# Steps placed ahead across five stage seams, per-tile stores, and one normalisation moved to ScalarE

## The chip, the core and the metric

One core of a Trainium2 chip runs the whole program. The metric is the device time of one execution in microseconds (us). Engines are named TensorE (PE; its weight loads PEld), VectorE (DVE), ScalarE (ACT), GpSimd (POOL) and SyncE (SP, which only issues DMAs here).

## The reference

The input x is 32 x 256 tokens of 128 numbers, 8192 rows. Four residual blocks follow each other, each on the layer-normalised x:

```python
x = x + attn_a(_layernorm(x))   # q,k,v by 128x128 weights; softmax within groups of 16 tokens
x = x + ffn(_layernorm(x))
x = x + attn_b(_layernorm(x))   # qkv by a 128x384 weight, 16 heads of 8 numbers over 256 rows
x = x + ffn(_layernorm(x))      # same weights as the first ffn
```

`ffn` has two parts: a gated MLP of 512 inner numbers (`silu(h Wg) * (h Wu)`, then `Wd`), and a choice of experts: per token and head the 8 best of 128 keys on each of two sides, the 8 best of their sums, a softmax over those, and a weighted sum over rows of two tables of 2048 experts.

## The kernel before

x stays in on-chip memory for the whole program (`x_all`), as 64 tiles of 128 tokens; a pair is two tiles, and there are 32 pairs (`NB`). There are five stages, in this order: attention A (25 to 153 us of the span), the first ffn (to 1106), qkv (to 1201), attention B (to 1788), the second ffn (to 2741), and then the store. Every engine runs its own program of all stages, in order, and meets the others only at semaphores (`wait_ge`, `sem_inc`, `then_inc`); there is no barrier between stages, but each engine's work of a stage stands wholly behind its work of the stage in front.

**Pair stages** (`run_pairs`). Attention A and qkv run over steps k = -3 to NB + 1; a step does one piece for each of several pairs in flight. In both, VectorE takes mean and variance of pair k + 3 (`pair_stats_dve`), GpSimd normalises pair k + 2 into `h2` in four operations (`pair_norm_pool`, L342 to L352; `h2` has two slots), TensorE transposes it (`pair_turn_pe`, L361), ScalarE copies the transpose to `h2_t` (`pair_turn_act`, L370). In qkv TensorE then multiplies it by the 128x384 weight (L508, printed at L271 where every matmul is recorded), VectorE adds the bias (L491), and SyncE stores 384 KB per pair to `qkv_scratch` (L520) from a buffer of two slots; the slot of pair k - 1 comes free in SyncE's step k. The next stage reads `qkv_scratch` back in another layout: 384 KB in pieces of 96 bytes (`load`, L559).

**Attention B** (`run_batches`) runs over steps k = -3 to NB, each with 16 inner steps s. For pair k GpSimd splits the loaded rows into 16-bit parts (`split`, L583 to L600), TensorE turns them, VectorE and ScalarE copy the turned q and k, SyncE writes q into the padded `q_pads` with 4 DMAs (`pad`, L568), TensorE makes scores and VectorE their row maxima (`max_of`, L637); then q is turned once more with the maxima, ScalarE takes the exponentials (L693), and values, transposes and a projection (L801) lead to `add_x` (L663), one pair later. GpSimd clears `q_pads` once, at the end of qkv (L477).

**The ffn** (`run_steps`) runs over tiles. `begin` does tile 0's first steps: statistics (`stats_of`), `norm_of` on GpSimd, `normalise` on ScalarE (L1108), `turn_h`, `copy_ht`, `split_h`, then `sims` on TensorE (a 1-column product L1166 and six 512-column matmuls into `ps_sim`), then `sorted_keys` (eight MAX8) on VectorE. Each step k then has on TensorE six groups of 12 matmuls (`pre_activations`: gate, up, four of the expert table), `spread_weights` of tile k - 1 (L1225), `sims` of tile k + 1 and `outputs` of tile k - 1; on VectorE `choose`, gating, one-hots and `weigh`; on GpSimd `scores_of` and others; on ScalarE a 1-column Silu `sw_last` (L1134, a load of the Silu table in front of it), five Silus (L1121), `normalise` of tile k + 1, the exponentials (L1151, another table load). Each tile's weights go through four DMAs on SyncE (`diag`, L1008), which `spread_weights` waits for.

At the very end SyncE waits for all engines and stores all of x in one DMA (L1294).

## Time and profile before

| what | us |
|---|---|
| median of 3 runs (lowest, highest) | 2755.15 (2752.49, 2755.84) |
| the profiled execution's own time | 2754.39 |
| its span | 2752.6 |
| TensorE matmul busy | 2527.3 |
| VectorE busy | 2183.4 |
| GpSimd busy | 1742.5 |
| ScalarE busy | 1460.8 |

The busy times overlap, so they do not add up to the span. In the profiled execution 1.8 us of the time lie outside the span. The granted TensorE clock is 0.98 of full speed as a mean over the span.

### The profile page before, as it was taken

The numbers are of one execution on the slowest core, as the hardware profiler recorded it, in microseconds if no ns is written. First come the engines' busy times: TensorE is split into PE (matmuls) and PEld (weight loads), VectorE is DVE, ScalarE is ACT, GpSimd is POOL, SyncE is SP. The second block draws the span as 40 slices with busy tenths as digits, with TensorE's granted clock in tenths as the row PEclk, the third lists the DMA queues.
The fourth block names the chain that finished last, engine by engine and source line by source line (L and its number), as shares of the span: only waits on it lengthen the run. The fifth ranks groups of instructions, "written<-read, shape, count | busy, mean of one in ns | idle before, by whom it ended". The sixth has DMA issues, their size and how long they took to land. (4 is left out here: it accounts for less than half of the span.)

```text
span 2752.6 us, 87885 instructions
## 1 busy us (share of the span) xinstructions
PE 2527.3 (92%) x29840; PEld 2118.5 (77%) x29840; DVE 2183.4 (79%) x6379; ACT 1460.8 (53%) x2693; POOL 1742.5 (63%) x2502
## 2 busy tenths in 40 slices
PE   5879999999999998659999999889999999999997
PEld 4769999999999998325555555479999999999996
DVE  5768888888888887557777777478888888888885
ACT  4645555555555554116777777645555555555552
POOL 4558777877787776652222222167877787778774
PEclk9989999999999999979999999989999999999998
DMA  3000000000000000333333333000000000000002
GB/s 126 0 9 20 19 19 16 19 19 19 15 19 19 19 15 21 110 102 61 54 54 54 54 54 54 17 14 19 19 19 17 17 19 19 17 17 19 19 18 75
DMA packets 205555, 89.26 MB, mean 32 GB/s; under 512 B 145456, under 2 KB 187696, under 8 KB 204592
## 3 DMA queue, kind: packets, MB, share of 16 engines
q1 hardware_dynamic: 205488, 88.40, 14.5%
q8 instruction: 38, 0.62, 0.1%
q14 instruction: 29, 0.24, 0.0%
HBM read 21.24 MB, written 16.78 MB: 14 GB/s over the span
## 5 line engine op out<-in xcount | busy, mean ns | idle before, releaser
L271 PE MATMUL ps_g<-diag,onehot 128*128 128x64 f16 x8192 | 523.0, 246 | 24.0 <-PEq L1219 11.6
L271 PEld LDWEIGHTS ps_g<-diag,onehot 128*128 128x128 f16 x8192 | 477.5, 123 | 46.7 <-issue 44.3
L271 PE MATMUL ps_w<-h_parts,w_high 128*128 128x128 f16 x5120 | 485.4, 219 | 26.9 <-PEq L1195 26.9
L1121 ACT ACTIVATE act<-ps_w 128x512 f32<-128x512 f32 x640 | 380.5, 595 | 229.0 <-ACTq L1120 228.7
L271 PEld LDWEIGHTS ps_pv<-up_rows,hid 128*128 128x128 f32 x4096 | 477.0, 192 | 23.4 <-issue 5.9
L271 PE MATMUL ps_pv<-up_rows,hid 128*128 128x128 f32 x4096 | 478.4, 275 | 4.4 <-PEq L1229 4.1
L271 PE MATMUL ps_w<-h_parts,w_low 128*128 128x128 f16 x2560 | 456.9, 219 | 0.0
L637 DVE TENSOR_REDUCE row_max<-ps_sim 128x2 f32<-128x512 f32 x512 | 345.1, 689 | 131.7 <-DVEq L636 126.5
L271 PEld LDWEIGHTS ps_w<-h_parts,w_high 128*128 128x128 f16 x5120 | 393.9, 98 | 59.9 <-issue 48.0
L951 DVE TENSOR_TENSOR hid<-ps_g,act 128x512 f32<-128x512 f32 x512 | 340.5, 684 | 92.1 <-DVEq L946 91.9
L1154 ACT ACTIVATE w_parts_t<-weight_t 128x512 f16<-128x512 f32 x128 | 80.7, 630 | 621.1 <-ACTq L1153 621.1
L913 DVE TENSOR_TENSOR onehot<-key_no,y_pair_t 128x4096 f16<-128x4096 f16 x128 | 401.1, 3134 | 10.3
L1068 POOL TENSOR_TENSOR over<-score,best 128x512 f32<-128x512 f32 x128 | 402.4, 3144 | 0.0
L693 ACT ACTIVATE prob_b<-ps_w 128x512 f32<-128x512 f32 x512 | 300.4, 600 | 155.9 <-ACTq L692 155.6
L1082 POOL TENSOR_TENSOR w_parts_t<-weight_t,w_parts_t 128x512 f16<-128x512 f32 x128 | 148.0, 1156 | 230.4 <-POOLq L1081 225.1
L271 PEld LDWEIGHTS ps_w<-h_parts,w_low 128*128 128x128 f16 x2560 | 250.7, 98 | 0.0
L883 DVE MAX8 top<-ps_sim 128x8 f32<-128x128 f32 x1024 | 212.1, 275 | 14.3 <-DVEq L881 14.3
L271 PE MATMUL ps_w<-q_pads,k_xt 128*128 128x256 f16 x1024 | 196.8, 274 | 24.4 <-PEq L756 21.5
L593 POOL MEMSET q_x<- 128x64 f16 x32 | 4.9, 152 | 323.3 <-POOLq L591 323.3
L271 PE MATMUL ps_sim<-k_xt,q_pads 128*128 128x256 f16 x1024 | 199.5, 278 | 9.9 <-PEq L744 9.3
L1151 ACT ACT_TABLE_LOAD x128 | 164.2, 1283 | 32.0 <-ACTq L1150 32.0
L271 PE MATMUL ps_pv<-up_rows,hid_mlp 128*128 128x128 f32 x1024 | 178.0, 297 | 0.0
(134 smaller groups left out, 4806.6 us busy)
## 6 DMA issues: line engine op xcount, KB each, us to landing
diag<-w_parts_t SPq DMA_DIRECT2D x512, 64.0 KB, 2.0
q_pads<-q_xt SPq DMA_DIRECT2D x256, 64.0 KB, 2.1
qkv_scratch<-qkv_sb SPq DMA_DIRECT2D x32, 384.0 KB, 2.5
rows<-qkv_scratch SPq DMA_DIRECT2D x32, 384.0 KB, 4.5
x_all<-in_x SPq DMA_DIRECT2D x4, 1024.0 KB, 11.7
out_x<-x_all SPq DMA_DIRECT2D x1, 4096.0 KB, 11.1
w_full<-in_down_t SPq DMA_DIRECT2D x1, 1024.0 KB, 6.5
up_rows<-in_up_rows SPq DMA_DIRECT2D x1, 1024.0 KB, 14.3
```

The source lines that it names most:

```text
L271: return pe.matmul(o, l, r, start=start, stop=stop)
L593: pool.memset(q_x[:, p, :, :, NX:NX + 2], 0.0)
L637: dve.tensor_reduce(row_max[:, p % 2, :, hd], ps_sim[:, hd % 2, :].rearrange("p (s r) -> p s r", s=2), AX_X, ALU.max).then_inc(b_smax_free, 1)
L693: eng.activation(prob_b[:, hd % 8, :, :].rearrange("p s r -> p (s r)"), ps_w[:, hd % 2, :], ACT.Exp, scale=SCALE).then_inc(b_prob, 1)
L883: dve.max(top[:, l, :], ps_sim[:, l // 4, (l % 4) * KEYS:(l % 4 + 1) * KEYS])
L913: dve.tensor_tensor(onehot[:, p, :, :].rearrange("p g (k two) -> p g k two", two=2), key_no[:, :].rearrange("p (k two) -> p k two", two=2) ...
L951: dve.tensor_tensor(part(hid[:, :, :]), gb, part(act[:, p, 0:16, :]), ALU.mult).then_inc(g_free, 1)
L1068: pool.tensor_tensor(over[:, :, :, :], score[:, :, :, :], pairs(best[:, :, TOP - 1], False), ALU.subtract)
L1082: pool.tensor_tensor(w_parts_t[:, 1, :, :], weight_t[:, :, :], w_parts_t[:, 0, :, :], ALU.subtract).then_inc(lows_ready, 1)
L1121: return eng.activation(act[:, p, c:c + 4, :].rearrange("p c t -> p (c t)"), ps_w[:, b % 2, :], ACT.Silu)
L1151: eng.activation(shifted_e[:, :], shifted[:, :], ACT.Exp).then_inc(exps_ready, 1)
L1154: eng.activation(w_parts_t[:, 0, :, :], weight_t[:, :, :], ACT.Copy).then_inc(part_ready, 1)
```

## The change

1. **First ffn tile.** `begin` is empty in both ffn stages. Tile 0's statistics, normalisation, transpose (now into `ps_sim` bank 1), copies, `split_h`, the six matmuls of `sims`, `sorted_keys` and `choose` stand in the last steps of attention A and of attention B. The 1-column product (`last_sim`) stays in the ffn, now behind gate and up of step 0.
2. **First pairs of qkv.** Statistics of pairs 0 and 1 and their transposes stand in the first ffn's `end`.
3. **qkv normalisation.** GpSimd only makes the scale and the shift (`pair_rstd_pool`); ScalarE applies them with two activations per pair (`pair_norm_act`).
4. **First batches of attention B.** The loads of pairs 0 to 2 are issued behind the store of pair 28; `q_pads` is cleared in four quarters, and pairs 0 and 1 are split between them.
5. **Store.** In the second ffn every tile of x is stored (64 KB) when it is complete, on SyncE behind the `diag` DMAs.

The functions `stats_of`, `sorted_keys`, `choose`, `norm_of`, `split_h`, `normalise`, `copy_ht`, `turn_h`, `sims`, `split` and `load` move unchanged to an outer level unless shown.

In the helpers (GpSimd, then ScalarE, then TensorE):

```diff
+        def pair_rstd_pool(pool, k, p):
+            if not is_pair(k, 2):
+                return
+            pool.wait_ge(a_mv, 1)
+            pool.sem_inc(a_mv, -1)
+            pool.wait_ge(a_h_free, 1)
+            pool.sem_inc(a_h_free, -1)
+            pool.tensor_scalar(rstd2[:, p, :, 1], mv2[:, p, :, 1], EPS, None, ALU.add)
+            pool.drain()
+            pool.tensor_tensor(rstd2[:, p, :, 0], rstd2[:, p, :, 1], exponents[:, 0:1].to_broadcast([P, 2]), ALU.pow)
+            pool.drain()
+            for half in range(2):
+                i = pool.tensor_scalar(rstd2[:, p, half, 2:3], mv2[:, p, half, 0:1], rstd2[:, p, half, 0:1], -1.0,
+                                       ALU.mult, ALU.mult)
+            i.then_inc(a_rstd, 1)
+            pool.drain().then_inc(a_mv_free, 1)
...
+        def pair_norm_act(eng, k, p):
+            if not is_pair(k, 2):
+                return
+            eng.wait_ge(a_rstd, 1)
+            eng.sem_inc(a_rstd, -1)
+            for half in range(2):
+                i = eng.activation(h2[:, p, half, :], x2(k + 2, half), ACT.Identity, scale=rstd2[:, p, half, 0:1],
+                                   bias=rstd2[:, p, half, 2:3])
+            i.then_inc(a_h, 1)
...
+        def last_sim(pe, p):
+            pe.wait_ge(ht_ready, 1)
+            pe.sem_inc(ht_ready, -1)
+            mm(pe, ps_t[:, P:P + 1], h_t[:, p, :], last_down[:, :]).then_inc(last_done, 1)
+        def sims(pe, p, with_last=True):
+            if with_last:
+                last_sim(pe, p)
```

Attention A: what is hung behind which step on VectorE, ScalarE, TensorE and GpSimd:

```diff
-            run_pairs(dve, step)
+            def first_keys(dve):
+                dve.drain().then_inc(t_free, 1)
+                sorted_keys(dve, 0)
+                choose(dve)
+            run_pairs(dve, step, after={NB - 3: lambda dve: stats_of(dve, 0), NB: first_keys})
...
-            run_pairs(eng, step)
+            run_pairs(eng, step, after={NB - 2: lambda eng: normalise(eng, 0, 0),
+                                        NB - 1: lambda eng: copy_ht(eng, 0, ps_sim[:, 1, :])})
...
-            run_pairs(pe, step)
+            run_pairs(pe, step, after={NB - 1: lambda pe: turn_h(pe, 0, ps_sim[:, 1, :]),
+                                       NB: lambda pe: sims(pe, 0, with_last=False)})
...
+            norm_of(pool)
+            split_h(pool, 0)
```

qkv: GpSimd, VectorE, TensorE, ScalarE, SyncE:

```diff
-            pads = q_pads[:, :, :, :, :, :, :].rearrange("p n a u j s r -> p (n a u j s r)").bitcast(F32)
-            run_pairs(pool, pair_norm_pool)
-            pool.memset(pads, 0.0)
-            pool.drain().then_inc(b_cleared, 1)
+            run_pairs(pool, pair_rstd_pool)
+            for n, parity in ((0, 0), (0, 1), (1, 0), (1, 1)):
+                pads = q_pads[:, n, parity, :, :, :, :].rearrange("p u j s r -> p (u j s r)").bitcast(F32)
+                pool.memset(pads, 0.0)
+                pool.drain().then_inc(b_cleared, 1)
+                if n == 0:
+                    split(pool, parity)
...
+            run_pairs(dve, step, first=-1)
...
+            run_pairs(pe, step, first=0)
...
+                pair_norm_act(eng, k, p)
+                pair_turn_act(eng, k, p)
...
+            def first_loads(sp):
+                for k in range(3):
+                    load(sp, k, k)
+            run_pairs(sp, step, after={NB - 4: first_loads})
```

Attention B: SyncE, GpSimd, VectorE, ScalarE, TensorE:

```diff
+                if at(k, -1, 0):
+                    sp.wait_ge(b_cleared, k + 2)
                 if is_pair(k, 1):
                     pad(sp, p + 1, q_xt, q_pad, b_qt_copied, b_padded)
+                if at(k, 0):
+                    sp.wait_ge(b_cleared, 4)
                 if is_pair(k):
                     pad(sp, p, q_xt2, q_pad2, b_qt2_copied, b_padded2)
-                if is_pair(k, 3):
+                if is_pair(k, 3) and not at(k, -3, -2, -1):
...
+                if is_pair(k, 2) and not at(k, -2, -1):
                     split(pool, (p + 2) % 4)
+                if at(k, NB - 1):
+                    norm_of(pool)
                 if is_pair(k):
                     split_v(pool, p)
                 if is_pair(k, -1):
                     add_bias(pool, k - 1)
+                if at(k, NB - 1):
+                    split_h(pool, 0)
...
+                    if s == 0 and at(k, NB - 1):
+                        stats_of(dve, 0)
                     if s == 6 and is_pair(k, -1):
                         normalise_ctx(dve)
+                    if s == 7 and at(k, NB):
+                        choose(dve)
                     if s == 11 and is_pair(k, -1):
                         add_x(dve, k - 1)
                     if s == 12 and is_pair(k, 3):
                         copy_qt(dve, p + 3)
+                    if s == 13 and at(k, NB - 1):
+                        sorted_keys(dve, 0)
...
+                    if s == 1 and at(k, NB - 1):
+                        normalise(eng, 0, 0)
+                    if s == 10 and at(k, NB - 1):
+                        copy_ht(eng, 0, ps_sim[:, 1, :])
...
+                    if s == 9 and at(k, NB - 1):
+                        pe.wait_ge(b_smax_free, 2)
+                        turn_h(pe, 0, ps_sim[:, 1, :])
+                    if s == 14 and at(k, NB - 1):
+                        sims(pe, 0, with_last=False)
```

The ffn: VectorE (two places), SyncE, TensorE (two places), and the end on SyncE:

```diff
+                if part == 2 and not at(k, 0, 1):
+                    dve.sem_inc(x_done, 1)
...
+                if part == 1:
+                    for k in (-3, -2):
+                        pair_stats_dve(dve, k, k % 2)
                 gate_experts(dve, 1, (0, 1, 2, 3))
+                if part == 2:
+                    dve.sem_inc(x_done, 1)
                 add_output(dve, NT - 1)
+                if part == 2:
+                    dve.drain().then_inc(x_done, 1)
...
+                if part == 2 and not at(k, 0, 1):
+                    if not at(k, 2):
+                        sp.wait_ge(stored, 16)
+                        sp.sem_inc(stored, -16)
+                    store(sp, k - 2)
+            def store(sp, k):
+                sp.wait_ge(x_done, 1)
+                sp.sem_inc(x_done, -1)
+                sp.dma_start(out[:, bass.ts(k, D)], xt(k)).then_inc(stored, 16)
+            def end(sp):
+                if part == 2:
+                    store(sp, NT - 2)
+                    store(sp, NT - 1)
...
+                if at(k, 0) and part in BEGUN_AHEAD:
+                    if part == 1:
+                        pe.wait_ge(t_free, 1)
+                    last_sim(pe, p)
...
+                if part == 1:
+                    pe.wait_ge(sim_free, 1)
+                    for k in (-2, -1):
+                        pair_turn_pe(pe, k, k % 2)
                 outputs(pe, 1)
...
-            sp.dma_start(out, x[:, :]).then_inc(stored, 16)
-            sp.wait_ge(stored, 16)
+            sp.wait_ge(stored, 16 * 3)
```

Three places of the instruction order. In them ps_w, ps_g, ps_sim and ps_pv are accumulation banks, h_parts is the split tile, up_rows and hid belong to the ffn's output.

TensorE at the end of attention A, before: the last two pairs' probabilities are transposed and multiplied, then the ffn begins.

```order
47 L271 MATMUL ps_g<-qk_a 128x128 x2
48 L459 MATMUL ps_g<-ident,prob 128x128 x2
49 L271 MATMUL ps_pv<-v_a,prob_t 128x128 x2
50 L459 MATMUL ps_g<-ident,prob 128x128 x2
51 L271 MATMUL ps_pv<-v_a,prob_t 128x128 x2
52 L1161 MATMUL ps_pv<-ident,h 128x128
53 L271 MATMUL ps_pv<-last_down,h_t 128x1
54 L271 MATMUL ps_sim<-w_high,h_parts 128x512 x2
```

The same place now:

```order
47 L482 MATMUL ps_sim<-ident,h 128x128
48 L274 MATMUL ps_g<-qk_a 128x128 x2
49 L598 MATMUL ps_g<-ident,prob 128x128 x2
50 L274 MATMUL ps_pv<-v_a,prob_t 128x128 x2
51 L274 MATMUL ps_sim<-w_high,h_parts 128x512 x2
52 L274 MATMUL ps_sim<-w_low,h_parts 128x512
53 L274 MATMUL ps_sim<-w_high,h_parts 128x512 x2
54 L274 MATMUL ps_sim<-w_low,h_parts 128x512
55 L598 MATMUL ps_g<-ident,prob 128x128 x2
56 L274 MATMUL ps_pv<-v_a,prob_t 128x128 x2
```

The tile's transpose and its six 512-column matmuls now stand in front of the last pair's two steps; row 57 on is the ffn's gate.

SyncE from the end of qkv into attention B, before:

```order
38 L520 DMA qkv_scratch<-qkv_sb 128x2x384 x4
39 L559 DMA rows<-qkv_scratch 128x32x24 x2
40 L568 DMA q_pads<-q_xt 32x4x256 x4
41 L559 DMA rows<-qkv_scratch 128x32x24
42 L568 DMA q_pads<-q_xt 32x4x256 x8
43 L559 DMA rows<-qkv_scratch 128x32x24
```

and now:

```order
38 L696 DMA qkv_scratch<-qkv_sb 128x2x384
39 L688 DMA rows<-qkv_scratch 128x32x24 x3
40 L696 DMA qkv_scratch<-qkv_sb 128x2x384 x3
41 L737 DMA q_pads<-q_xt 32x4x256 x12
42 L688 DMA rows<-qkv_scratch 128x32x24
```

Three loads moved in front of the last three stores.

TensorE at the end of the first ffn, before:

```order
534 L271 MATMUL ps_pv<-up_rows,hid 128x128 x16
535 L361 MATMUL ps_sim<-ident,h 128x128 x4
536 L271 MATMUL ps_w<-qkv_t,h_t 128x384 x2
537 L361 MATMUL ps_sim<-ident,h 128x128 x2
```

and now:

```order
534 L399 MATMUL ps_sim<-ident,h 128x128 x4
535 L274 MATMUL ps_pv<-up_rows,hid 128x128 x16
536 L274 MATMUL ps_w<-qkv_t,h_t 128x384 x2
537 L399 MATMUL ps_sim<-ident,h 128x128 x2
```

The transposes of pairs 0 and 1 moved in front of the ffn's last 16 output products.

## Rows read from the trace of the kernel before

**Rows 1.** The page, part 1, busy time: us, share of the span, instructions.

```profile
PE 2527.3 (92%) x29840; PEld 2118.5 (77%) x29840; DVE 2183.4 (79%) x6379; ACT 1460.8 (53%) x2693; POOL 1742.5 (63%) x2502
```

**Rows 2.** Timeline of TensorE from attention A into the ffn: start, length, instruction, [idle before].

```profile
150.50 1.19 PE L271 MATMUL ps_pv<-v_a,prob_t 128*128 128x128 f32 x4 [0.66 <-PEq L464]
...
156.91 0.56 PE L271 MATMUL ps_pv<-last_down,h_t 128*128 128x1 f32 x2 [0.72 <-PEq L1165]
...
158.09 1.01 PE L271 MATMUL ps_sim<-w_high,h_parts 128*128 128x512 f16 x2 [0.62 <-PEq L1171]
...
160.61 0.42 PE L271 MATMUL ps_w<-h_parts,w_high 128*128 128x128 f16 x2
```

**Rows 3.** Timeline of ScalarE in the first ffn step of the first ffn.

```profile
162.22 0.60 ACT L1121 ACTIVATE act<-ps_w 128x512 f32<-128x512 f32 x1 [3.08 <-ACTq L1120]
...
169.81 1.28 ACT L1151 ACT_TABLE_LOAD   x1 [2.29 <-ACTq L1150]
```

**Rows 4.** Window at the first seam: length, busy us by engine, PEclk, DMA share, GB/s.

```profile
147.00:161.00 14.00, 6.64 (x26) 3.66 (x25) 3.29 (x12) 4.04 (x11) 2.03 (x5) 0.59 0.01 2
```

**Rows 5.** Timeline of TensorE (two rows) and ScalarE from attention B into the ffn.

```profile
1785.69 1.19 PE L271 MATMUL ps_g<-out_t,ctx_t 128*128 128x128 f32 x4 [0.66 <-PEq L798]
...
1795.38 0.42 PE L271 MATMUL ps_w<-h_parts,w_high 128*128 128x128 f16 x2
...
1804.60 1.28 ACT L1151 ACT_TABLE_LOAD   x1 [2.20 <-ACTq L1150]
```

**Rows 6.** The same windows view for the last full batch of attention B.

```profile
1765.00:1780.00 15.00, 13.20 (x130) 5.32 (x122) 1.27 (x4) 12.05 (x26) 0.00 (x0) 1.00 0.01 1
```

**Rows 7.** Timeline of TensorE from the first ffn into qkv.

```profile
1101.85 3.81 PE L271 MATMUL ps_pv<-up_rows,hid 128*128 128x128 f32 x32 [1.03 <-PEq L1229]
...
1116.33 2.69 PE L271 MATMUL ps_w<-qkv_t,h_t 128*128 128x384 f32 x4
```

**Rows 8.** Timeline of GpSimd, then VectorE, ScalarE and TensorE, in the qkv loop.

```profile
1153.23 0.61 POOL L350 TENSOR_TENSOR h<-x_all,mv 128x256 f32<-128x256 f32 x1 [0.34 <-POOLq L348]
1154.02 0.61 POOL L352 TENSOR_TENSOR h<-h,rstd 128x256 f32<-128x256 f32 x1 [0.18 <-POOLq L341]
...
1155.24 0.49 DVE L331 BATCH_NORM_STATS2 stats<-x_all 128x6 f32 x2 [0.35 <-DVEq L329]
...
1156.11 1.20 DVE L491 TENSOR_TENSOR qkv_sb<-ps_w,qkv_bias 128x384 f32<-128x384 f32 x2
...
1155.39 0.38 ACT L370 ACTIVATE h_t<-ps_sim 128x256 f32<-128x256 f32 x1 [2.40 <-ACTq L368]
...
1154.78 0.41 PE L361 MATMUL ps_sim<-ident,h 128*128 128x128 f32 x2 [0.59 <-PEq L359]
1155.08 1.53 PE L271 MATMUL ps_w<-qkv_t,h_t 128*128 128x384 f32 x4
```

**Rows 9.** Source view of L1108: ns min/median/max.

```profile
L1108 ACT ACTIVATE h<-x_all,rstd x128: 481/483/495, 155.2 to 2698.1; 128x128 f32 x116, 128x128 f32<-128x128 f32 x12
```

**Rows 10.** Timeline from qkv into attention B: TensorE, SyncE, VectorE.

```profile
1191.44 1.53 PE L271 MATMUL ps_w<-qkv_t,h_t 128*128 128x384 f32 x4
...
1204.01 2.66 SPq L559 DMA_DIRECT2D rows<-qkv_scratch  x1
...
1218.94 1.29 DVE L637 TENSOR_REDUCE row_max<-ps_sim 128x2 f32<-128x512 f32 x2 [5.21 <-DVEq L636]
```

**Rows 11.** The page, part 6, DMA issues: KB each, median us from issue to landing.

```profile
diag<-w_parts_t SPq DMA_DIRECT2D x512, 64.0 KB, 2.0
...
qkv_scratch<-qkv_sb SPq DMA_DIRECT2D x32, 384.0 KB, 2.5
...
out_x<-x_all SPq DMA_DIRECT2D x1, 4096.0 KB, 11.1
```

**Rows 12.** Timeline of a middle step of the second ffn: SyncE, then TensorE.

```profile
1870.75 2.41 SPq L1008 DMA_DIRECT2D diag<-w_parts_t  x4
...
1875.01 1.06 PE L271 MATMUL ps_g<-diag,onehot 128*128 128x64 f16 x16
```

More of the change, by code:

```diff
@@ L294, in run_steps, with at, run_pairs @@
             end(eng)
+        def at(k, *ks):
+            return isinstance(k, int) and k in ks
         NB = NT // 2
         scratch_row = scratch_tok.rearrange("n p (c e) -> (n p c) e", e=24).rearrange("(m r) e -> m r e", r=P)
-        def run_pairs(eng, step):
-            for k in range(-3, 2):
+        NX = 24
+        def run_pairs(eng, step, first=-3, after=None):
+            after = after or {}
+            for k in range(first, 2):
                 step(eng, k, k % 2)
+                after.get(k, lambda e: None)(eng)
             with eng.Fori(0, (NB - 6) // 2) as i:
@@ new lines, in turn_h @@
+        def turn_h(pe, p, bank=ps_t):
+            pe.wait_ge(h_ready, 1)
+            pe.sem_inc(h_ready, -1)
+            pe.transpose(bank[:, 0:P], h[:, p, :], ident[:, :]).then_inc(ht_done, 1)
+        def last_sim(pe, p):
[6 more added lines that the diff above has]
+            pe.wait_ge(sim_free, 1)
+            pe.sem_inc(sim_free, -1)
+            pe.wait_ge(h_parts_ready, 1)
+            pe.sem_inc(h_parts_ready, -1)
+            for b in range(2):
+                s = slice(SIM + 512 * b, SIM + 512 * b + 512)
+                for n, w in enumerate((w_high, w_high, w_low)):
+                    i = mm(pe, ps_sim[:, b, :], h_parts[:, p, n, :], w[:, s], start=n == 0, stop=n == 2)
+            i.then_inc(sim_ready, 1)
@@ L373, in attn_a_dve @@
+        BEGUN_AHEAD = (1, 2,)
         def attn_a_dve(dve):
@@ L976, in step @@
             def step(dve, k, p):
-                choose(dve)
+                if not at(k, 0):
+                    choose(dve)
                 if not at(k, 0, 1):
@@ L1393, in _ @@
             end_phase(pe, 2)
-PHASES = ["attn_a", "ffn", "qkv", "attn_b", "ffn"]
+PHASES = ["attn_a", "ffn1", "qkv", "attn_b", "ffn2"]
 def kernel(**inputs):
```

235 lines of the change are left out of this document (110 added, 125 removed).

## The prediction

> **What bounds the kernel now.** I read the page first: TensorE is busy 92% of the span [rows 1], so little is to be had inside the two ffn stages, and the question is what the seams cost. Then the timeline around each seam, engine by engine, to see what the first instruction of the new stage waits for. From attention A into the ffn TensorE ends its last matmuls at 150.50 + 1.19 = 151.69 and begins the ffn's first useful group (gate) at 160.61: 8.9 us, filled by a chain in which one engine works at a time (statistics, normalisation, transpose, copy, then the six 512-column matmuls from 158.09) [rows 2]. In this stretch its granted clock is 0.59, near the lower of its two levels, 1.2 of 2.4 GHz [rows 4]. From attention B the same chain stands between 1785.69 + 1.19 = 1786.9 and 1795.38 [rows 5]. From the ffn into qkv, pair 1's product comes at 1116.33, though the ffn's output ends at 1101.85 + 3.81 = 1105.7 [rows 7]. From qkv into attention B, 27.5 us lie between the product of pair 28 (1191.44) and the first row maximum (1218.94), and the store at the end lands 11.1 us after its issue, with nothing beside it [rows 10, 11]. Last I read the qkv loop: its period is (1191.44 - 1116.33) / 27 = 2.78 us a pair [rows 7, 10], while TensorE's own work in it is 1.53 + 0.41 [rows 8]. GpSimd sets it: it never waits for another engine there, only for its own drains, and two of its four operations take 0.61 each.
>
> I sum against the profiled execution (2754.4 us), 0.8 below the median of the runs shown.
>
> **Attention A into the ffn: -6.5.** The chain in front of the six matmuls goes into steps in which its engines have gaps, and I cost it at nothing there; if the gaps closed it would be some 0.5 of ScalarE and 0.4 of TensorE per tile moved. The six matmuls I count in full, at the lower clock: 160.61 - 158.09 = 2.5 [rows 2]. They now stand ahead of the last pair's steps, so gate begins at 151.7 + 2.5 = 154.2 instead of 160.6. But what the ffn's first step hands on is the exponentials (they lead to the weights and so to `diag`). Before, their table load began at 169.81, after 2.29 of idling behind the last Silu (which so ended at 167.5), because the scores were late [rows 3]. Now VectorE has sorted and chosen before, so the Silus decide, and they are later in relation to gate: the 1-column product and with it the Silu table load now come behind gate and up. First Silu: 2 x 1.26 for gate and up (each has half the columns of the six matmuls), 0.56 for the product and 0.3 to hand over, 1.28 for the load, in sum 4.7 after gate's start (before: 162.22 - 160.61 = 1.6). From the first Silu to the end of the last it was 5.3, of which about 1 is caught up, since two banks are full by then [rows 2, 3]. So 4.7 + 4.3 = 9.0, and the load of exponentials at 154.2 + 9.1 = 163.3: 6.5 earlier. Bounds: 4.5, nothing caught up and one more microsecond lost in attention A; 10, the matmuls in gaps and the upper clock.
>
> **Attention B into the ffn: -6.8.** The same pieces. In the batch that takes them TensorE is busy 13.2 of 15 us and ScalarE 12.05 [rows 6], so they don't all fit: 1.3 for the matmuls at the upper clock and half of ScalarE's 0.48 + 0.5, together 1.8 longer. Gate starts at 1786.9 + 1.8 = 1788.7, the exponentials' load at +9.1 = 1797.8 instead of 1804.6 [rows 5]. Bounds 4.5 and 9.5. VectorE's share (`sorted_keys`, `choose`) is free: it sits idle there but for 1.27 of 15 us [rows 6].
>
> **The ffn into qkv: -4.5.** Statistics of pairs 0 and 1 are ready early. ScalarE's program is normalise 0, copy 0, normalise 1, so the transpose of pair 1 waits for pair 0's copy, and the ffn's output products queue behind it: 0.61 from transpose to copy, 0.38, then 2 activations (0.40 + 0.48), a hand-over and 0.41 [rows 8, 9] make 2.5, against the 1.03 in which TensorE stood idle there anyway [rows 7]. So this costs 1.5. The last x is then added at 1107.6; pair 2's statistics (0.8), GpSimd (1.7), ScalarE (0.9), TensorE (0.5) and the hand-overs bring pair 1's product to 1111.8, against 1116.33. Bounds 3 and 7.7 (no queueing at all).
>
> **The loop of qkv: -13.0.** GpSimd loses 0.34 + 0.61 + 0.18 + 0.61 of its 2.78 and gains two 1-column operations, shorter than the 0.61 of a wide one: 1.04 + at most 1.2 = 2.2. ScalarE gains 2 x 0.48 and its ring with TensorE becomes transpose to copy 0.61, copy 0.38, two activations 0.88, hand-over 0.1: 2.0. TensorE alone needs 1.9, VectorE 1.20 + 0.49 + some 0.4 for the aggregation and the drains (estimated) = 2.1. A slot of the store's buffer is written (1.2), issued (0.3) and landed (2.5) in turn, two slots: 2.0 [rows 8, 9, 11]. Five rings within 0.3 of each other don't run at the largest, they add waits; I take 2.30. 27 periods x 0.48 = 13.0. Bounds: 2.10 gives 18.4, 2.60 gives 4.9.
>
> **qkv into attention B: -3.8.** The clearing in quarters and the two splits take GpSimd off the path. What stands on it instead is the DMA queue. A load is many pieces of 96 bytes; the second of two held SyncE for 2.66 us [rows 10], which I take as what one costs the DMA engines. From the product of pair 28 on: its store is issued at +2.5, the three loads from +3.2, their data is through at +3.2 + 0.9 + 3 x 2.66 = +12.1, the store of pair 29 behind them lands at +14.4, only then has VectorE a slot for pair 31 (1.2), whose store lands at +18.5, and SyncE reaches the q copies of attention B: 4 issues of 0.6, 2.0 to land [rows 11, 12] and a matmul, +23.7 for the first maximum instead of +27.5. Bounds: 0, and 9.1 if stores pass loads (then the split is on the path, +18.4).
>
> **The last store: -9.0.** 64 KB landed in 2.0, 384 KB to the same kind of memory in 2.5, all of x in 11.1 [rows 11]; I take 2.1. Bounds 8 and 9.1. The 62 stores before it stand behind `diag` in SyncE's order, and VectorE gets one semaphore increment a tile. In the middle of the ffn the fourth `diag` is issued at 1870.75 + 2.41 - 0.6 = 1872.6, lands 2.0 later, and TensorE uses it at 1875.01 [rows 12]: some 0.4 of slack. A delay of 0.02 a tile makes **+1**; bounds 0 and +6.
>
> Sum: -6.5 - 6.8 - 4.5 - 13.0 - 3.8 - 9.0 + 1 = -42.6, and 2754.4 - 42.6 = **2712**. With all terms at their small ends it is 2735, at their large ends 2691.
>
> **Rivals.**
> *The clock stays up at the seams* (chance 0.15). TensorE ran these stretches at 0.59 mean clock because it did next to nothing in them [rows 4]; now it has work in them. Then gate and up cost 0.63 each instead of 1.26 and the six matmuls 1.3 instead of 2.5: some 3 us at either ffn seam, 2706. Against: even filled, attention A's last pairs leave TensorE waiting for probabilities. By the Trainium skill ("TensorE: Matmul & The Clock Gate", Part 1) the throttled state is the default and activity releases it; by that rule the higher clock would come, and 2706 with it.
>
> *One ring of the qkv loop is longer than I see* (0.17), most likely TensorE to ScalarE and back, since ScalarE now does three things a pair in fixed order. At 2.60 the loop gives 4.9: 2720.
>
> *The moved steps cost what they save* (0.08). If attention A and B grow by the whole chain, both ffn terms go to about zero: 2725.
>
> *Slower* (0.02). SyncE's `store` waits for x and for the store before; if that or the small writes hold back the next `diag`, TensorE waits in every tile of the second ffn. The slack is 0.4; with 1.1 us of delay a tile, 0.7 is lost 62 times, 43.4 us, and the gain of 43.6 (without the +1) is gone; from there on it is slower, and at 1.3 it is 2754.4 - 43.6 + 55.8 = 2767. The DMA engines are nearly idle in this stage, which speaks against it. The Trainium skill's page "DMA: Bandwidth & Descriptors" (Bandwidth) speaks against the edit, asking for transfers of 1 MiB and more and calling those under 64 KB dominated by descriptors.
>
> *The loads don't delay the stores* (0.10): qkv into attention B gives 9.1, and 2707.
>
> *The change doesn't do what it says* (0.01): some wait in the last steps of the stages keeps the moved work where it was, and only the store's end differs but for what the loop loses; within 0.2%.
>
> The forecast itself has 0.47, with 2704 to 2722 as its own range. Only the last of these and the slower one do not lie far below the 0.2% (5.5 us) that a measurement of this kernel can tell from no change. For 8 in 10 I go from 2697, which takes in the two gains together with some of a faster loop, to 2728, the slow loop together with half of the lost seams. Faster 0.97, the same 0.01, slower 0.02.
>
> **What would show it.** Gate of the first ffn near 154 and its exponentials' table load near 163; at the other ffn seam both 6 to 7 earlier in relation to the last projection. A qkv period of 2.3, with GpSimd now showing waits. The stores of pairs 29 to 31 landing late, and VectorE idle before the last two bias additions for some 7 us in all. The span ending 2 to 3 us after the last addition to x. I am wrong if the qkv period is above 2.6 or below 2.1, if the second ffn's period per tile grows by over 0.1, or if attention A or B grows by over 4.

## The result, and the profile after

The changed kernel takes **2724.4 us** (median of 4 runs, 2723.4 to 2726.0); the kernel before took 2755.5 beside it (2752.5 to 2756.5). The ratio is 0.9891, with a 95% interval of 0.9879 to 0.9904: 31.1 us faster. The forecast was 2712 within 2697 to 2728, so the sign and the range hold, and the size is 12 us off. The result lies outside the 2704 to 2722 that the forecast gave as its own range. The profiled execution took 2725.3, with a span of 2723.4 (2752.6 before).

The ledger below follows one milestone per stage through both traces. "Late by" is the milestone's time in the changed kernel less its time before; the term is what one row adds to the row above.

| milestone | before | after | late by | term | forecast |
|---|---|---|---|---|---|
| first ffn, step 0: table load of the exponentials | 169.81 | 159.74 | -10.1 | **-10.1** | -6.5 |
| product of pair 1 in qkv | 1116.33 | 1102.15 | -14.2 | **-4.1** | -4.5 |
| product of pair 28 | 1191.44 | 1170.01 | -21.4 | **-7.3** | -13.0 |
| first row maximum of attention B | 1218.94 | 1194.85 | -24.1 | **-2.7** | -3.8 |
| second ffn, step 0: table load | 1804.60 | 1774.13 | -30.5 | **-6.4** | -6.8 |
| second ffn: last output products | 2736.74 | 2717.05 | -19.7 | **+10.8** | +1 |
| end of the span | 2752.6 | 2723.4 | -29.2 | **-9.5** | -9.0 |

Four of the seven terms lie within 1.2 of the forecast. Three don't: attention A's seam, the qkv loop and the second ffn. Most of the experiments are about the last two.

**Attention A into the ffn.** Timeline of TensorE, then ScalarE, as in [rows 2, 3], and the window of [rows 4]:

```profile
148.21 1.06 PE L274 MATMUL ps_sim<-w_high,h_parts 128*128 128x512 f16 x2
...
152.12 0.27 PE L274 MATMUL ps_w<-h_parts,w_high 128*128 128x128 f16 x2
```

```profile
147.00:161.00 14.00, 9.49 (x93) 7.18 (x93) 9.35 (x37) 7.57 (x17) 7.31 (x9) 0.87 0.01 2
```

The six wide matmuls (first row) begin at 148.21, in a gap of attention A: its last products end at 152.28, 0.6 later than before, and gate begins at 152.12. Two of its matmuls take 0.27, where before they took 0.42 [rows 2]: the granted clock of the window is 0.87 instead of 0.59, and gate ran at the upper of the two levels. Both things are the large end of the forecast's bounds.

**The first ffn into qkv.** Timeline of TensorE, to be read against [rows 7]:

```profile
1091.25 0.41 PE L399 MATMUL ps_sim<-ident,h 128*128 128x128 f32 x2
1093.16 0.41 PE L399 MATMUL ps_sim<-ident,h 128*128 128x128 f32 x2 [1.49 <-PEq L397]
1093.40 3.74 PE L274 MATMUL ps_pv<-up_rows,hid 128*128 128x128 f32 x32
...
1102.15 1.13 PE L274 MATMUL ps_w<-qkv_t,h_t 128*128 128x384 f32 x2
```

The output products queue behind pair 1's transposes, which wait 1.49, as forecast.

**The loop of qkv**, one pair: TensorE, ScalarE, GpSimd, then VectorE, to be read against [rows 8]:

```profile
1129.80 0.41 PE L399 MATMUL ps_sim<-ident,h 128*128 128x128 f32 x2 [0.73 <-PEq L397]
1130.46 1.53 PE L274 MATMUL ps_w<-qkv_t,h_t 128*128 128x384 f32 x4 [0.25 <-PEq L671]
...
1131.15 0.88 ACT L389 ACTIVATE h<-x_all,rstd 128x128 f32 x2 [0.36 <-ACTq L387]
...
1131.65 0.23 POOL L373 TENSOR_SCALAR rstd<-mv 128x2 f32<-128x2 f32 x1 [0.72 <-POOLq L372]
```

```profile
1130.56 0.49 DVE L342 BATCH_NORM_STATS2 stats<-x_all 128x6 f32 x2 [0.70 <-DVEq L340]
1131.12 0.25 DVE L345 BATCH_NORM_AGGREGATE mv<-stats 128x2 f32<-128x6 f32 x2
1131.50 1.20 DVE L657 TENSOR_TENSOR qkv_sb<-ps_w,qkv_bias 128x384 f32<-128x384 f32 x2
1133.05 0.49 DVE L342 BATCH_NORM_STATS2 stats<-x_all 128x6 f32 x2 [0.35 <-DVEq L340]
1133.61 0.25 DVE L345 BATCH_NORM_AGGREGATE mv<-stats 128x2 f32<-128x6 f32 x2
1133.89 1.02 DVE L657 TENSOR_TENSOR qkv_sb<-ps_w,qkv_bias 128x384 f32<-128x384 f32 x2
1135.62 0.49 DVE L342 BATCH_NORM_STATS2 stats<-x_all 128x6 f32 x2 [0.70 <-DVEq L340]
```

The period is (1170.01 - 1102.15) / 27 = 2.51, not 2.30. GpSimd, which set it before, now waits 0.72; TensorE and ScalarE wait too. VectorE hardly waits. From its first statistics operation here to the second it is 2.49: 1.94 of operations, some 0.2 of small gaps, and 0.35 for the drain and semaphore instructions ahead of the statistics. From the second to the third it is 2.57: there the loop's branch stands, and 0.70 are idle ahead of the statistics, but the two bias additions take 1.02 and not 1.20. The 1.20 holds a short wait: the pair's product ends at 1131.99 on TensorE (1130.46 + 1.53), and the second addition can't begin before that. So the branch does not come on top of the 2.49; in the pair without it VectorE spends part of the same time on TensorE's product.

**qkv into attention B.** VectorE waits for slots of the store's buffer, because three loads stand ahead of the stores. SyncE, then VectorE:

```profile
1173.02 6.19 SPq L688 DMA_DIRECT2D rows<-qkv_scratch  x3
1179.32 8.11 SPq L696 DMA_DIRECT2D qkv_scratch<-qkv_sb  x3
...
1182.60 1.02 DVE L657 TENSOR_TENSOR qkv_sb<-ps_w,qkv_bias 128x384 f32<-128x384 f32 x2 [8.39 <-DVEq L656]
...
1185.41 0.56 DVE L657 TENSOR_TENSOR qkv_sb<-ps_w,qkv_bias 128x384 f32<-128x384 f32 x1 [1.79 <-DVEq L656]
...
1194.85 1.29 DVE L794 TENSOR_REDUCE row_max<-ps_sim 128x2 f32<-128x512 f32 x2 [5.79 <-DVEq L793]
```

**The second ffn.** One group of the view by lines, over 600 us in the middle of it (busy, mean ns, then idle before), first in the kernel before, then in the changed one:

```profile
L968 DVE SCALAR_TENSOR_TENSOR weight<-over,score_e 128x512 f32<-128x512 f32 x41 | 28.4, 692 | 14.1 <-DVEq L967 14.1
```

```profile
L1105 DVE SCALAR_TENSOR_TENSOR weight<-over,score_e 128x512 f32<-128x512 f32 x41 | 28.4, 693 | 20.1 <-DVEq L1104 20.1
```

This is the weighing operation, in front of which the changed kernel increments `x_done`. Its idle time grew by 6.0 over 41 tiles, 0.15 a tile, which is what the tile grew by: 14.47 before, 14.57 and 14.67 in turn now. And **the end**, the last addition to x:

```profile
2717.18 4.59 SPq L1170 DMA_DIRECT2D out_x<-x_all  x2
2721.01 0.29 DVE L1072 TENSOR_TENSOR x_all<-ps_pv,x_all 128x128 f32<-128x128 f32 x1 [4.15 <-DVEq L1071]
```

The span ends 2.1 after that addition; it was 11.6 before.

The 56 tiles in the middle give 8.3 of the stage's 10.8. The first tile gives 0.8 (15.58 for 14.81), and the second, the fourth and the last but one some 0.45 each. The first tile's part is the clock. A window in it in the changed kernel, then the same stretch of it in `l_spread` (below), which has the same seam and a first tile of 14.81:

```profile
1784.00:1789.00 5.00, 5.00 (x47) 4.94 (x46) 3.30 (x4) 2.50 (x7) 4.76 (x4) 0.53 0.16 38
```

```profile
1778.00:1783.00 5.00, 5.00 (x63) 4.93 (x62) 3.79 (x4) 2.50 (x7) 4.76 (x4) 0.75 0.17 39
```

TensorE is busy throughout in both, and the granted clock is 0.53 in one and 0.75 in the other. Of the thirteen traces with this seam, six have the short stretch at the lower clock and a first tile of 14.6 to 14.8, and seven a stretch twice as long and 15.0 to 15.6. What decides between them no run shows.

### The profile page after: what moved, and what is told of

It is laid out like the page before. It is cut to its first block and busy times, and to the rows that moved or that the text cites. A ratio compares the mean times of both kernels' runs of the same rounds, so it can differ in the third digit from the quotient of the medians.

```text
span 2723.4 us, 88412 instructions
## 1 busy us (share of the span) xinstructions
PE 2528.3 (93%) x29840; PEld 2117.7 (78%) x29840; DVE 2181.9 (80%) x6379; ACT 1488.9 (55%) x2757; POOL 1729.2 (63%) x2505
## 3 DMA queue, kind: packets, MB, share of 16 engines
q1 hardware_dynamic: 214560, 88.40, 14.2%
## 5 line engine op out<-in xcount | busy, mean ns | idle before, releaser
L274 PE MATMUL ps_w<-q_pads,k_xt 128*128 128x256 f16 x1024 | 196.5, 273 | 24.1 <-PEq L923 21.1
L274 PE MATMUL ps_sim<-k_xt,q_pads 128*128 128x256 f16 x1024 | 198.9, 277 | 11.5 <-PEq L911 11.2
## 6 DMA issues: line engine op xcount, KB each, us to landing
up_rows<-in_up_rows SPq DMA_DIRECT2D x1, 1024.0 KB, 13.8
```

Source lines behind the costliest of these rows:

```text
L274: return pe.matmul(o, l, r, start=start, stop=stop)
```

## The experiments

Each kernel was timed beside the kernel before on the same chip. "Against the change" is its gain over the kernel before less the 31.1 of the changed kernel, since the chips' medians for the kernel before differ by up to 2.5 us. The intervals reach some 4 us to either side, so by the times alone a difference from the changed kernel of under some 5 us is not told from none; where the text goes below that, it goes by the traces, each of one execution.

| kernel | median | ratio to before, 95% | against the change |
|---|---|---|---|
| `s_done_on_drain` | 2718.2 | 0.9869 (0.9854 to 0.9884) | -5.2 |
| `s_inc_one_store` | 2733.3 | 0.9924 (0.9910 to 0.9937) | +9.9 |
| `s_one_store` | 2725.4 | 0.9896 (0.9881 to 0.9911) | +2.0 |
| `q_norm_ahead` | 2723.7 | 0.9886 (0.9871 to 0.9901) | +0.4 |
| `f_frees_ride` | 2708.0 | 0.9831 (0.9817 to 0.9844) | -16.0 |
| `q_dve_unrolled` | 2716.8 | 0.9864 (0.9849 to 0.9879) | -7.2 |
| `l_spread` | 2719.0 | 0.9872 (0.9856 to 0.9887) | -5.0 |
| `q_gpsimd_norm` | 2729.8 | 0.9911 (0.9896 to 0.9926) | +5.8 |
| `combined` | 2700.9 | 0.9810 (0.9797 to 0.9824) | -21.0 |
| `a_not_ahead` | 2733.5 | 0.9927 (0.9914 to 0.9941) | +11.5 |
| `x_shift16` | 2720.4 | 0.9882 (0.9867 to 0.9898) | -1.6 |
| `combined_fewer_waits` | 2687.4 | 0.9763 (0.9749 to 0.9776) | -34.8 |

### What slowed the second ffn

**The increment rides on a drain.**

```diff
-                if part == 2 and not at(k, 0, 1):
-                    dve.sem_inc(x_done, 1)
-                weigh(dve, p)
+                weigh(dve, p, part == 2 and not at(k, 0, 1))
...
-                dve.drain()
+                i = dve.drain()
+                if done:
+                    i.then_inc(x_done, 1)
```

> The changed kernel, but x_done is incremented by the drain that weigh has anyway (in place of a sem_inc of its own ahead of weigh), in the 62 middle steps of the second ffn. My theory: VectorE's own chain of a tile is what bounds the ffn, semaphore instructions included, and the added one costs it 0.14 to 0.20 us a tile (its idle before the weighing operation grew from 0.34 to 0.54, sum over 41 tiles from 14.1 to 20.1 us), so the second ffn gets back 9 to 11 us: 2724.4 - 10 = 2714.4, and the idle before the weighing operation returns to 0.34. Rival: the stores (SyncE's waits in front of the next diag, or their data beside diag's) cost those 10.8 us; then nothing changes, 2724 within 1.

The idle before the weighing operation went back to 14.1 over 41 tiles, and the mean tile from 14.64 to 14.54: 63 x 0.10 = 6.6 in the trace, 5.2 in the time, less than the 9 to 11 expected. The instruction on VectorE it is; the stores were still all made. The rival, nothing gained, is out. The tile stays 0.05 above 14.48, and the rows say where: weighing, then the transpose behind the drain, first in `s_one_store` (below), whose drain carries nothing, then here.

```profile
2414.38 0.69 DVE L1105 SCALAR_TENSOR_TENSOR weight<-over,score_e 128x512 f32<-128x512 f32 x1 [0.34 <-DVEq L1104]
...
2415.18 1.06 DVE L1111 STREAM_TRANSPOSE weight_t<-weight 128x512 f32<-128x512 f32 x1
```

```profile
2403.90 0.69 DVE L1105 SCALAR_TENSOR_TENSOR weight<-over,score_e 128x512 f32<-128x512 f32 x1 [0.34 <-DVEq L1104]
...
2404.74 1.07 DVE L1113 STREAM_TRANSPOSE weight_t<-weight 128x512 f32<-128x512 f32 x1
```

From start to start it is 0.80 without and 0.84 with the increment on the drain.

**The increments kept, one store.**

```diff
-                sp.dma_start(out[:, bass.ts(k, D)], xt(k)).then_inc(stored, 16)
...
+                    sp.wait_ge(x_done, NT)
+                    sp.dma_start(out[:, :], x[:, :]).then_inc(stored, 16)
```

> The changed kernel with all its semaphore increments on VectorE, but with one store of the whole result at the end in place of the 64 stores. VectorE theory: the second ffn stays as slow as in the changed kernel, and only the last store is added back, 9.5 us: 2734. Rival (stores hold back diag): the second ffn gets its 10.8 us back: 2724.4 + 9.5 - 10.8 = 2723.

The mean tile stayed at 14.64 without a single store beside it, and the time rose by 9.9. The stores' DMAs cost the ffn nothing measurable.

**The storing undone altogether** (the increments gone too).

> The changed kernel with the whole of the tile by tile storing undone (one store at the end, no increment of x_done but the last). Both theories: 2724.4 + 9.5 - 10.8 = 2723, so the storing as made is worth nothing by itself; if it comes out at 2734 the 10.8 us lost in the second ffn have another cause (for example a phase shift of the engines that the seam leaves behind).

The mean tile is 14.50, and the time 2.0 above the changed kernel's, near what either theory gave. So the storing by tile, as it was made, was worth about 2 us, which is not told from nothing: 9.5 gained at the end, nearly all of it paid for by the increments. Its first tile still takes 15.59 and its second 14.85 (14.81 and 14.47 before), so some 1.2 at the start of the second ffn is not the increments' doing; 0.8 of it is the clock of the first tile, as above.

**Two increments out of the way, in both ffns.** `x_done` rides on the statistics of the next tile, `act_free` on the drain in `weigh`.

```diff
-                    dve.sem_inc(act_free, 1)
...
+                i = dve.drain()
+                if frees:
+                    i.then_inc(act_free, 1)
...
+                i = dve.bn_stats(stats[:, :], xt(k + 1))
+                if done:
+                    i.then_inc(x_done, 1)
```

> The changed kernel with two increments taken out of VectorE's way: x_done rides on the statistics operation of the next tile and act_free (both ffns) on the drain inside weigh, each no longer an instruction of its own. Theory: VectorE's chain still bounds both ffns, at 0.1 to 0.17 us for an increment that stands alone: against the changed kernel -6 to -10 for x_done (measured -6.2 for it alone in the run before) and a further -12 to -20 for act_free over 125 tiles: 2695 to 2706. Rival: once x_done is out of the way TensorE's own work (busy 0.98) bounds the tile, and act_free is worth nothing: 2718.

2708.0 lies between the two: mean tiles of 14.44 in the first ffn (14.48) and 14.45 in the second (14.64). The idle before the weighing operation fell from 0.34 to 0.25, so an increment that stands alone takes 0.09; the drain that carries one now takes some 0.05 more (weighing to transpose 0.84, as above). The difference of 0.04 is what the tile lost. `x_done` on the statistics operation shows no cost: from that operation's start to the next it is 0.15 with and without. So the semaphore instructions on VectorE do lie on the tile's path, as the theory says, and its -12 to -20 for `act_free` was too much because the drain isn't free: 125 x 0.04 = 5. That VectorE alone bounds the tile does not follow (see the last experiment).

**Where the code lies.** The tiles of 14.57 and 14.67 in turn showed the 0.10 at one and the same source line, in one of the two copies of the step in a loop round.

```diff
+                if part == 2:
+                    for _ in range(16):
+                        dve.sem_inc(unused, 1)
```

> The changed kernel with 16 increments of a semaphore that nobody reads, on VectorE once ahead of the second ffn's first tile, so that all of VectorE's code behind it lies 16 instructions further on. In the changed kernel the tiles of the second ffn take 14.57 and 14.67 in turn, with the same source line idle for 0.43 and 0.54; with qkv written out for VectorE, all of them 14.57. Theory (where VectorE's instructions lie decides whether one of the two tiles of a loop round pays 0.10 more): the pattern changes to one value for both, or the 0.10 moves to another line; from 2724.4 + 1.5 for the increments to 3.1 less than that. Rival (the 0.10 comes from how the engines stand to each other after the seam): 14.57 and 14.67 stay, 2726.

Timeline of the weighing operation in two tiles in a row, in the changed kernel and here:

```profile
2393.58 0.69 DVE L1105 SCALAR_TENSOR_TENSOR weight<-over,score_e 128x512 f32<-128x512 f32 x1 [0.54 <-DVEq L1104]
2408.15 0.69 DVE L1105 SCALAR_TENSOR_TENSOR weight<-over,score_e 128x512 f32<-128x512 f32 x1 [0.43 <-DVEq L1104]
```

```profile
2404.43 0.69 DVE L1106 SCALAR_TENSOR_TENSOR weight<-over,score_e 128x512 f32<-128x512 f32 x1 [0.43 <-DVEq L1105]
2418.99 0.69 DVE L1106 SCALAR_TENSOR_TENSOR weight<-over,score_e 128x512 f32<-128x512 f32 x1 [0.44 <-DVEq L1105]
```

The 0.10 is gone, with the same instructions in the loop: mean tile 14.56 instead of 14.64, 5.0 us. Of these 0.75 are the first tile's clock, 3.1 the loop, and the rest the second, the fourth and the last but one tile, which are back at 14.6. Against the change only 1.6 was measured, which is not told from none; 1.4 are the 16 increments by the 0.09 above, and in the traced execution the first ffn's first tile took 16.81 instead of 14.82. There TensorE's clock fell, though nothing ahead of that tile was changed: from 170 to 175 the granted clock was 0.69, and 1.00 in the changed kernel. So the extra instruction costs 0.09 in every tile, and a further 0.10 in every second one depends on what stands ahead of it in VectorE's program. That it is the position itself, and not something else that these 16 instructions change, is the likeliest reading and not shown. The first tile's clock is no part of it.

### What sets the qkv loop

**ScalarE one pair ahead.**

```diff
-                pair_norm_act(eng, k, p)
+                pair_norm_act(eng, k + 1, 1 - p)
                 pair_turn_act(eng, k, p)
```

> The changed kernel with ScalarE in qkv normalising pair k+3 before it waits for the transposes of pair k+2. At the seam ffn to qkv the transpose of pair 1 no longer stands behind the copy of pair 0, and the ffn's last output products start 1.0 to 1.5 us earlier (TensorE's idle of 1.49 before the second pair of transposes goes). In the loop: theory VectorE (its 1.9 us of work and some 0.6 of semaphores, drains and branches fill the 2.51 of a pair) says no change of the period, in all -1 to -1.5: 2723. Rival (the ring ScalarE, TensorE, ScalarE sets the period, since ScalarE idles 0.75 for the transposes): the period falls to about 2.3, in all -7: 2717.

The period is 2.53, as without it: the ring of ScalarE and TensorE, my rival in the prediction, is not the bound. From the end of the last one-hot products to the output products it is 1.0 instead of 2.0, so pair 1's transposes no longer hold them; in the time nothing of this is to be told (+0.4). Its traced execution is 4 us longer than the median of its runs, and shows attention A's seam at the lower clock:

```profile
153.27 0.42 PE L274 MATMUL ps_w<-h_parts,w_high 128*128 128x128 f16 x2
...
162.32 1.28 ACT L1288 ACT_TABLE_LOAD   x1 [0.18 <-ACTq L1287]
```

From gate's start to the table load it is 9.05, against 7.62 at the upper clock. The other eleven traces with this seam have gate at the upper clock and the load at 157.75 to 159.74.

**VectorE's qkv written out.**

```diff
-            run_pairs(dve, step, first=-1)
+            for k in range(-1, NB + 2):
+                step(dve, k, k % 2)
```

> The changed kernel with VectorE's program of qkv written out, without its loop (26 pairs in 13 rounds); the other engines keep theirs. Theory (VectorE sets the period of 2.51, and its loop's branch is the 0.35 by which its idle before the statistics alternates, 0.35 and 0.70): 13 x 0.35 = 4.5 less, the period falls to 2.33, in all 2720. Rival (another ring, such as the store's slots or TensorE's, sets it): within 1 of 2724.

```profile
1129.65 1.20 DVE L657 TENSOR_TENSOR qkv_sb<-ps_w,qkv_bias 128x384 f32<-128x384 f32 x2 [0.49 <-DVEq L656]
1131.10 0.49 DVE L342 BATCH_NORM_STATS2 stats<-x_all 128x6 f32<-128x128 f32 x2 [0.24 <-DVEq L340]
```

The idle before the statistics is 0.24 in every pair, and VectorE now has another wait, 0.49 ahead of the bias, for TensorE's product. The period is 2.41, where 2.33 was expected: VectorE's instructions did set it, and 0.10 below VectorE waits for TensorE. The branch took 0.35 more idling in every second pair, but 0.10 a pair and not 0.17 came back, since VectorE then meets TensorE's product. That is 2.8 us of the 7.2; another 4.3 came from the second ffn, where all tiles but the first take 14.57 though nothing in that stage was changed, the effect that `x_shift16` then tried.

**The normalisation back on GpSimd.**

```diff
-            run_pairs(pool, pair_rstd_pool)
+            run_pairs(pool, pair_norm_pool)
...
-                pair_norm_act(eng, k, p)
                 pair_turn_act(eng, k, p)
```

> The changed kernel with the normalisation in qkv back on GpSimd (its four operations a pair), all else as changed. Theory: the period returns from 2.51 to 2.76-2.78, +6.8 to +7.3 over 27 pairs, less 1.0 at the seam (pair 1's transposes no longer wait behind the copy of pair 0 on ScalarE): 2724.4 + 6 = 2730.5. If it is below 2727, the normalisation's place was worth less than its period says.

The period is 2.79 and the time 5.8 more: the move to ScalarE was worth its 7.5 of the loop, less what it loses at the ffn's end.

### The seams

**The three first loads apart.**

```diff
-            def first_loads(sp):
-                for k in range(3):
-                    load(sp, k, k)
-            run_pairs(sp, step, after={NB - 4: first_loads})
+            run_pairs(sp, step, after={1: lambda sp: load(sp, 0, 0), NB - 4: lambda sp: load(sp, 1, 1),
+                                       NB - 3: lambda sp: load(sp, 2, 2)})
```

> The changed kernel with the three first loads of attention B apart: the first behind the store of pair 1, the second behind that of pair 28, the third behind that of pair 29, instead of all three behind pair 28's. Theory (the loads' data delays the stores behind them, and VectorE waits 8.4 and 1.8 us for slots): each load now costs at most 1.6 (2.66 less a slack of 1.0), only two stand ahead of a store whose slot is needed, so from the product of pair 28 to the first row maximum it is 17 to 20 instead of 24.8: 2724.4 - 5 = 2719. Rival (SyncE's time for issuing, or the splits on GpSimd, set the first maximum): within 1.5 of 2724.

SyncE, then VectorE, at the end of qkv:

```profile
1172.52 0.39 SPq L688 DMA_DIRECT2D rows<-qkv_scratch  x1
...
1176.07 1.02 DVE L657 TENSOR_TENSOR qkv_sb<-ps_w,qkv_bias 128x384 f32<-128x384 f32 x2 [2.32 <-DVEq L656]
...
1179.84 1.02 DVE L657 TENSOR_TENSOR qkv_sb<-ps_w,qkv_bias 128x384 f32<-128x384 f32 x2 [2.74 <-DVEq L656]
...
1188.80 1.29 DVE L792 TENSOR_REDUCE row_max<-ps_sim 128x2 f32<-128x512 f32 x2 [6.20 <-DVEq L791]
```

VectorE's waits are 2.3 and 2.7 instead of 8.4 and 1.8, and from pair 28's product (1169.51) to the first maximum it is 19.3 instead of 24.8. A load issued alone holds SyncE for 0.39, not for the 2.66 of [rows 10]: that figure was the wait of an issue behind the load in front. A store right behind one load held it for 1.8 and 2.2. The loads themselves do cost that much when they follow each other: in the changed kernel the three land at 1178.4, 1181.4 and 1184.2, some 2.9 apart.

**Attention A's seam undone.** The four `after=` entries of attention A's programs and their two lines on GpSimd are taken out, and `BEGUN_AHEAD` is `(2,)`.

> The changed kernel with the seam attention A to ffn as in the kernel before (nothing of the first tile in attention A's last steps), all else as changed. Theory (what the trace comparison gives for this seam, -10.1 up to the table load of the exponentials, all of it kept through the ffn, whose tiles take 14.48 in either kernel): +10, 2734.5. Rival, my forecast's size of it (6.5, the upper clock at this seam being chance): +6.5, 2731.

Gate starts at 160.83 and the window from 147 to 161 is back at a granted clock of 0.57. The time is 11.5 more: this seam is worth about 10, not 6.5. Nor is the upper clock at it a rare chance: eleven of the twelve traces with the seam have it.

### What can be had

**Four edits together.** `f_frees_ride`, `q_dve_unrolled`, `l_spread` and `q_norm_ahead` in one kernel.

> The changed kernel with four edits of the runs before together: the increments of x_done and act_free ride on other operations (-16.4 measured alone), VectorE's qkv written out (-7.6), the first loads of attention B apart (-5.4), ScalarE normalising one pair ahead (-0.7). If they add up: 2724.4 - 30.1 = 2694. Some of the 7.6 lay in the second ffn (its tile went from 14.62 to 14.57), which the first edit takes as well, so 2694 to 2699.

The four gains in the table add up to 27.8, and 21.0 were measured; 2700.9 lies 2 above the range expected. Every tile takes 14.43, so what the written-out qkv gave to the second ffn (4.3) was taken twice in the sum, and the qkv period is 2.47 here and not 2.41 (1.6).

**Two semaphore instructions less in a tile.**

```diff
-                for b in banks:
-                    dve.wait_ge(g_ready, 1)
-                    dve.sem_inc(g_ready, -1)
+                for n, b in enumerate(banks):
+                    dve.wait_ge(g_ready, n + 1)
...
+                dve.sem_inc(g_ready, -len(banks))
```

> The combined kernel, where VectorE lowers the count of ready expert banks once for two of them (wait for 1, then for 2, one decrement of 2) in place of once for each: two semaphore instructions less on VectorE in a tile of either ffn. Theory A (VectorE's chain still bounds the tile, 0.09 for each instruction): 126 x 0.18 = 22 less, 14.43 becomes 14.25, 2679. Theory B (at 14.43 TensorE's own work bounds it, since taking out act_free's increment gave only 0.04 of its 0.09): the tile stays at 14.40 to 14.43, 2697 to 2701.

```profile
2302.74 0.69 DVE L1088 TENSOR_TENSOR hid<-ps_g,act 128x512 f32<-128x512 f32 x1 [0.20 <-PE ps_g L274]
2303.68 0.69 DVE L1107 SCALAR_TENSOR_TENSOR weight<-over,score_e 128x512 f32<-128x512 f32 x1 [0.25 <-DVEq L1106]
```

Neither theory holds whole. The tile went to 14.34, 0.10 less where A said 0.18 and B at most 0.03; in the time 13.8 against `combined`. The first row names TensorE as the one that releases VectorE at the last bank. That name is new, the wait is not. TensorE, then VectorE, at the last two banks in `combined`:

```profile
2311.17 1.95 PE L274 MATMUL ps_g<-diag,onehot 128*128 128x64 f16 x32
...
2312.38 0.69 DVE L1089 TENSOR_TENSOR hid<-ps_g,act 128x512 f32<-128x512 f32 x1 [0.27 <-DVEq L1084]
2313.27 0.69 DVE L1089 TENSOR_TENSOR hid<-ps_g,act 128x512 f32<-128x512 f32 x1 [0.20 <-DVEq L1084]
```

TensorE ends the last bank at 2311.17 + 1.95 = 2313.12, and VectorE was done with the bank in front at 2313.07. So it waits for TensorE here too, and the profile names the decrement (L1084) only because that instruction stands between the wait and the operation. In the kernel before it is the same (2314.18 and 2314.12 in one tile). So no engine leads alone: a tile's path runs over TensorE's last two banks and then over VectorE, and an instruction of VectorE counts where it lies on that path. This fits the 0.10: the operation on the third bank starts 0.04 behind TensorE's end of that bank instead of 0.15, and the fourth follows it at TensorE's own distance of 0.89 in both kernels. At 0.9763 of the kernel before this is the fastest version that was run.

## Why the prediction was right, and where it was off

**Attention A's seam** (-6.5, found -10.1; undoing it +11.5). The term was mis-sized in two pieces, both at the bound of 10 that the forecast named: I counted the six matmuls in full ahead of gate (2.5), and they ran in a gap; I took the lower clock for gate and up, and the upper one was granted (2 x 0.6). Where the lower one was granted (`q_norm_ahead`), gate to table load took 9.05 and the forecast's 9.1 held. The rival "the clock stays up" was true here and not at attention B's seam, where pairs of gate's matmuls took 0.37 to 0.42. The Trainium skill's rule ("TensorE: Matmul & The Clock Gate", Part 1), that activity releases the clock, agrees with the granted clock of 0.87 against 0.59 at the first of them. At the second the granted clock was 0.50 over gate and up (1765.0 to 1768.2), though it had been 0.98 in the 5 us before, with TensorE busy for 2.25 of them.

**Attention B's seam** (-6.8, found -6.4) and **the ffn into qkv** (-4.5, found -4.1) were right in mechanism and size. Behind the first the second ffn's first two tiles took 1.2 more than before, 0.8 of it at the lower clock and not in every trace.

**The qkv loop** (-13.0, found -7.3). The mechanism was right (GpSimd off the path), the period not: 2.51 for 2.30. The step that failed is VectorE's ring, put at "1.20 + 0.49 + some 0.4 for the aggregation and the drains = 2.1". It measures 2.49 (1.94 of operations, 0.2 of small gaps, 0.35 of semaphores and drain) and 2.57 in turn (0.70 with the branch, and a shorter bias addition). The rival of 2.60 was nearer in size and named the wrong ring: ScalarE a pair ahead changed nothing, VectorE's branches removed took 0.10 off.

**qkv into attention B** (-3.8, found -2.7). That the loads hold back the stores was right, and `l_spread` shows it by its 5 us. Its price for a load, 2.66, was read off SyncE's wait, yet it is close to what the loads cost in a row: they landed some 2.9 apart, so the last one was through at +14.2 where the sum had +12.1, and the first maximum came at +24.8 instead of +23.7.

**The second ffn** (+1, found +10.8). This is the step that failed most. I looked for slack in SyncE and `diag`, found 0.4 there, and passed over "VectorE gets one semaphore increment a tile" as if it were free. The stores cost nothing, as the forecast said; the increment cost 0.09 a tile and, most likely by position, 0.10 more in every second one. The tile grew by 0.15, past the 0.1 that the forecast had named as its sign of being wrong. What should have told me is in the same page: TensorE is busy 92% and VectorE 79% [rows 1], but VectorE's share leaves out its semaphore instructions, and in the ffn some of those lie on the tile's path.

**The last store** (-9.0, found -9.5) was right. On the "slower" rival: the Trainium skill's page "DMA: Bandwidth & Descriptors" (Bandwidth) asks for transfers of 1 MiB and more, and here it did not matter. The 64 KB stores landed in 1.5 us (median of 64) and `s_inc_one_store`, without them, had the same tile.

The total was nearer than its terms by luck. Seam A and the store gave 4.1 more than forecast, the other five terms 17.4 less, 15.5 of it in the qkv loop and the second ffn; without the seam's 3.6 the result would have been 2728.0, at the edge of the range. The rivals of 2720 and 2725 are nearer in number than the forecast, and neither is what happened: the ring between TensorE and ScalarE was not the long one, and the moved steps kept their gains.

## What to carry to other kernels

An engine's busy share leaves out its semaphore instructions, drains and branches; before adding one to a loop, sum the ring of every engine from one operation to its next turn, idle included, and not the busy time alone. The name behind a wait is that of the last instruction before the operation, which can hide the engine that was waited for; compare the ends of the work itself. An increment should ride on an operation that is there anyway (a drain is second best). A change of a fraction of a microsecond in a stage that was not edited may come from the code in front of it, or from the granted clock, so compare the loop's period tile by tile before explaining it.

## What the runs showed of the hardware

- On VectorE an increment that stands alone took 0.09 us, one on a drain some 0.05, one on an operation nothing that the trace shows.
- The same loop on VectorE ran with 14.57 and 14.67 us in turn, or with 14.56 throughout, with 16 more instructions ahead of it.
- VectorE idled 0.70 ahead of the statistics in the pair with the loop's branch and 0.35 in the other; written out, 0.24 in both, and the period fell by 0.10.
- The same seam ran gate at the upper clock in eleven traces and at the lower in one; gate to table load took 7.6 and 9.05.
- Issuing a load of 384 KB in pieces of 96 bytes held SyncE for 0.39 alone, and for 2.6 to 3.0 right behind another; in a row they landed some 2.9 apart.
